# Bucketing both edge keys in one pass ahead of a graph network layer

### Which function is being tuned?

```python
x = x + _L0_gnn_ref(_layernorm(x), L0_gnn_weight, L0_gnn_bias, edge_index, edge_weight)
x = x + _L0_ffn_ref(_layernorm(x)[None], ...)[0]
x = x + _L1_gnn_ref(_layernorm(x), edge_index, L1_gnn_weight, ...)
x = x + _L1_ffn_ref(_layernorm(x)[None], ...)[0]

def _L0_gnn_ref(x, weight, bias, edge_index, edge_weight):
    src, dst = edge_index
    msg = logmap(x[src], x[dst], c) * edge_weight[:, None]
    agg = jax.ops.segment_sum(msg, dst, num_segments=N)
    u = expmap(agg, x, c)
    h = mobius_matvec(weight, u, c)
    ...
```

### What does the change do?

Both keys are handled together. The block number of an edge is computed from its key, and a mask is one comparison of that number with a constant. PE adds the column sums of all 50 masks into one bank (`count_blocks`), each into a partition of its own, by a shifted window of a table `spread`. One scan over the bank then gives running counts for all blocks of both keys, and a matmul with a table `earlier` gives their starts. For each mask two matmuls into one bank give the rank of every edge (`ranks`), and a predicated copy takes it where the mask is one (`positions`). The items come from one small matmul per key. New tables are built on POOL. The layer norm runs between the block starts and the ranks on DVE; ACT squares each block with an accumulating output into PSUM and makes the first bf16 part. The split, the bias and the first `local_nodes0` are reordered.

```diff
+            for k in range(2):
+                for off in range(2):
+                    step(pool.affine_select(out=of_block[:, k, :, :], in_=of_block[:, k, :, :], compare_op=ALU.not_equal,
+                                            fill=1.0, base=-64 * k - 32 * off, pattern=[[-1, NB], [0, EP]],
+                                            channel_multiplier=1))
+            pool.nop(nofuse=True).then_inc(S["tables_built"], 1)
...
-                        pe.matmul(a[:, 0:EC], ones_b[:, :], r, start=True, stop=True)
-                        pe.matmul(b[0:EP, 0:EC], before[:, :], r, start=True, stop=True).then_inc(S["rank_mm"], 1)
...
+            def count_blocks():
+
+                pe.wait_ge(S["consts"], 1)
+                pe.wait_ge(S["tables_built"], 1)
+                for which in range(2):
+                    for h in range(NB):
+                        if h % CH == 0:
+                            pe.wait_ge(S["hot_ready"], which * NC + h // CH + 1)
+                        at_row = 88 - 64 * which - h
+                        mm = pe.matmul(bank[7][0:KEYS, 0:EC], spread[:, at_row:at_row + KEYS], hot_all[:, which, h, :],
+                                       start=(which == 0 and h == 0), stop=(which == 1 and h == NB - 1))
+                mm.then_inc(S["totals_mm"], 1)
...
+            def ranks():
+
+                pe.wait_ge(S["ranks_ready"], 1)
+                for v in range(2 * NB):
+                    which, h = v % 2, v // 2
+                    if v >= 4:
+                        pe.wait_ge(S["rank_free"], v - 3)
+                    pe.matmul(bank[v % 4][0:EP, 0:EC], before[:, :], hot_all[:, which, h, :], start=True, stop=False)
+                    pe.matmul(bank[v % 4][0:EP, 0:EC], of_block[:, which, h, :], seen_parts, start=False, stop=True)\
+                        .then_inc(S["rank_mm"], 1)
...
-            serve(lambda: act.activation(tmp3, X, ACT.Square))
-            act.wait_ge(S["table0_ready"], 1)
+            for b in range(NB):
...
+                act.activation(bank[6 + b % 4 // 2][0:BN, b % 2 * D:(b % 2 + 1) * D], rows[:, b, 0:D], ACT.Square,
+                               accum_out=rows[:, b, D:D + 1]).then_inc(S["squared"], 1)
+            act.wait_ge(S["squared"], NB)
             act.dma_start(table0.rearrange("(b p) f -> p b f", p=BN), rows[:, :, 0:S0]).then_inc(S["table0_written"], 16)
+            copy(parts0[0].rearrange("p (b f) -> p b f", f=SP)[:, :, 0:S0], rows[:, :, 0:S0]).then_inc(S["part0_ready"], 1)
...
+            def block_masks():
+
+                do(ts(blk_i.bitcast(I32), keys, 1.0 / BN, 0.5 / BN - 0.5, ALU.mult, ALU.add))
+                do(dve.tensor_copy(blk_f, blk_i.bitcast(I32)))
+                do(stt(blk_d, blk_f, -float(BN), keys, ALU.mult, ALU.add))
+                ts(blk_up, blk_d, float(BN), None, ALU.is_ge)
+                do(ts(blk_down, blk_d, 0.0, None, ALU.is_lt))
+                do(tt(blk_f, blk_f, blk_up, ALU.add))
+                do(tt(block_no, blk_f, blk_down, ALU.subtract))
+                for which in range(2):
+                    for h in range(NB):
+                        ins = ts(hot_all[:, which, h, :], block_no[:, which * EC:(which + 1) * EC], float(h), None, ALU.is_equal)
+                        if h % CH == CH - 1:
+                            ins.then_inc(S["hot_ready"], 1)
...
+            def block_starts():
+
+                dve.wait_ge(S["totals_mm"], 1)
+                do(dve.tensor_tensor_scan(seen_t, bank[7][0:KEYS, 0:EC], ones_row[0:KEYS, :], 0.0, ALU.add, ALU.mult))
...
+            def positions():
+
+                dve.memset(places[0], 0.0)
+                do(dve.memset(places[1], 0.0))
+                for v in range(2 * NB):
+                    which, h = v % 2, v // 2
+                    dve.wait_ge(S["rank_mm"], v + 1)
+                    if v >= 2:
+                        dve.wait_ge(S["rank_free"], v - 1)
+                    dve.copy_predicated(places[which], hot_all[:, which, h, :].bitcast(U16), bank[v % 4][0:EP, 0:EC])                        .then_inc(S["rank_free"], 1)
+                dve.wait_ge(S["rank_free"], 2 * NB)
+                for which in range(2):
+                    dve.tensor_copy(pos[which][:, :], places[which]).then_inc(S["pos_ready"], 1)
+                dve.wait_ge(S["pos_ready"], 2)
+                dve.memset(marks[:, 19:20], 0.0).then_inc(S["items_ready"], 2)
+
+            block_masks()
+            order_check()
+            payloads()
+            block_starts()
...
+            items(0)
+            items(1)
+            positions()
+            dve.wait_ge(S["squared"], NB)
             do(dve.tensor_copy(sc[15][:, :], rows[:, :, D]))
...
-            do(dve.tensor_copy(part[0], rest))
+            dve.wait_ge(S["part0_ready"], 1)
+            do(tt(part[1], rest, part[0], ALU.subtract))
+            local_nodes0(0, 0, 0)
+            local_nodes0(1, 1, 0)
             dve.wait_ge(S["table0_written"], 16)
             do(tt(rest, rest, part[0], ALU.subtract))
-            do(dve.tensor_copy(part[1], rest))
-            do(tt(rest, rest, part[1], ALU.subtract))
-            do(dve.tensor_copy(part[2], rest))
-            dve.memset(rest, 0.0).then_inc(S["parts_ready"], 1)
+            dve.wait_ge(S["w_turned"], 2)
+            tt(part[2], rest, part[1], ALU.subtract).then_inc(S["parts_ready"], 1)
             dve.wait_ge(S["parts_ready"], 1)
-            local_nodes0(0, 0, 0)
-            local_nodes0(1, 1, 0)
+            do(dve.memset(rest, 0.0))
+            ball_of_bias()
```

More of the change, by code:

```diff
@@ L11 @@
 I32 = mybir.dt.int32
+U16 = mybir.dt.uint16
 D = 256
@@ L37 @@
 TU = 6
+KEYS = 96 + NB
 SC = 8
@@ L63 @@
 SERIES_BELOW = 0.04
-START = {"rank_free": 3, "hot_n_ready": 1, "xT_act": 1,
+START = {"hot_n_ready": 1, "xT_act": 1,
          "xT_dve": 1, "read_act": 1, "read_dve": 1, "stage_turned": 1,
@@ L191, in gnn_moe_kernel @@
         ones_row = sb("ones_row", [128, EC])
-        bounds = sb("bounds", [128, NB + 1])
         item_no = sb("item_no", [128, NI])
@@ L201, in gnn_moe_kernel @@
         pos = [sb("pos0", [EP, EC], I32), sb("pos1", [EP, EC], I32)]
-        ends = sb("ends", [128, NB + 1])
-        blk = [sb(f"blk{i}", [128, NB + 1]) for i in range(5)]
         pool_mark = sb("pool_mark", [1, 2])
         marks = sb("marks", [128, 20])
-        blk_i = [sb(f"blk_i{i}", [128, NB], I32) for i in range(2)]
         item_base = [sb(f"item_base{i}", [128, NI]) for i in range(2)]
@@ L212, in gnn_moe_kernel, with cut_tmp @@
         stage_pay = [sb(f"stage_pay{i}", [EP, SC * 4]) for i in range(2)]
-        junk_b = tmp_all[:, 0:D]
+        junk_b = tmp_all[:, NB * D - D:NB * D]
+        prep_at = [D]
+        def cut_tmp(n, dt=F32):
+            v = tmp_all[0:KEYS, prep_at[0]:prep_at[0] + n]
+            prep_at[0] += n
+            assert prep_at[0] <= NB * D - D
+            return v if dt is F32 else v.bitcast(dt)
+        of_block = cut_tmp(NB * EP, BF16).rearrange("p (w h n) -> p w h n", w=2, h=NB)
+        spread = tmp_all[0:EP, prep_at[0]:prep_at[0] + 106].bitcast(BF16)
+        prep_at[0] += 106
+        earlier = cut_tmp(128)
+        own_key = cut_tmp(2 * 128).rearrange("p (w n) -> p w n", w=2)
+        seen_t, seen_i, seen_f, seen_hi = cut_tmp(EC), cut_tmp(EC, I32), cut_tmp(EC), cut_tmp(EC)
+        seen_parts = cut_tmp(EC // 2, BF16)
+        items_ge = cut_tmp(2 * NI)
+        cnt_have, base_past, past_step = cut_tmp(2), cut_tmp(2), cut_tmp(2)
+        have_i = [cut_tmp(1, I32) for _ in range(2)]
         misplaced = sb("misplaced", [EP, 1])
@@ L233, in gnn_moe_kernel @@
         src_i, dst_i, w_e = cut(EC, EP, I32), cut(EC, EP, I32), cut(EC, EP)
[L234 to L240, removed]
+        keys = cut(2 * EC, EP)
+        key = [keys[:, 0:EC], keys[:, EC:2 * EC]]
+        pos_f = cut(EC, EP)
+        block_no = cut(EC, EP, BF16)
+        places = [pos_f, block_no.bitcast(F32)]
+        hot_all = cut(2 * NB * EC // 2, EP, BF16).rearrange("p (w h t) -> p w h t", w=2, h=NB)
+        later_hot = work[0:EP, at[0] - NB * EC // 2:at[0]]
+        blk_i, blk_f, blk_d, blk_up, blk_down = (later_hot[:, i * 2 * EC:(i + 1) * 2 * EC] for i in range(5))
         at[0] = 0
@@ L524, in _ @@
             pool.memset(ones_b[:, :], 1.0)
-            pool.iota(bounds[:, :], [[BN, NB + 1]], base=0, channel_multiplier=0, allow_small_or_imprecise_dtypes=True)
             pool.iota(item_no[:, :], [[1, NI]], base=0, channel_multiplier=0, allow_small_or_imprecise_dtypes=True)
@@ L544, in _, with step @@
             pool.tensor_copy(ident_b[:, :], ident[:, :]).then_inc(S["consts"], 1)
+            built = Count(7)
+            def step(ins):
+                ins.then_inc(S["cleared"], 1)
+                pool.wait_ge(S["cleared"], built.next())
+            pool.memset(spread, 0.0)
+            pool.memset(earlier, 0.0)
+            pool.memset(own_key, 0.0)
+            step(pool.memset(of_block, 0.0))
+            for off in range(2):
```

(143 more changed lines are left out.)

4 lines of the change are left out of this document (2 added, 2 removed).

### What did one profiled run look like?

One profiled execution on the slowest core, in us unless ns is written; L12 is line 12 of the kernel. 1 busy time (PEld: TensorE's weight loads), 2 busy tenths in 40 slices (PEclk: granted clock), 3 DMA queues, 4 the chain that ended last, 5 costly groups with the idle time before them and its releaser, 6 DMA issues.

```text
span 3085.8 us, 44812 instructions
## 1 busy us (share of the span) xinstructions
PE 1719.9 (56%) x9332; PEld 1237.9 (40%) x9333; DVE 2115.0 (69%) x8007; ACT 878.7 (28%) x2898; POOL 1679.8 (54%) x1576
## 2 busy tenths in 40 slices
PE   1110066676666666141288951677777777774382
PEld 0000044554554544130165530555555555553351
DVE  5888578878888867868722252877877877888342
ACT  0000053433443433111122100344345344442110
POOL 0000456555555545888877776666656656650234
PEclk8555588888888878565587865888888888886596
DMA  3000223333333267300000003333223223762153
GB/s 83 10 0 1 66 74 81 77 81 79 78 81 79 76 70 70 98 2 2 2 3 2 3 3 83 89 79 80 78 76 83 77 75 81 79 73 56 31 172 115
DMA packets 164179, 188.81 MB, mean 61 GB/s; under 512 B 89142, under 2 KB 130592, under 8 KB 163961
## 3 DMA queue, kind: packets, MB, share of 16 engines
q0 software_dynamic: 66816, 141.22, 22.8%
q1 hardware_dynamic: 83702, 31.43, 4.2%
q10 hardware_dynamic: 13444, 13.93, 1.4%
HBM read 156.49 MB, written 28.88 MB: 60 GB/s over the span
## 4 chain that ended last, share of the span: by engine, by line
DVE 39%; PE 25%; issue 21%; DVEq 5%; DMA 4%; POOL 3%; ACT 2%; SPq 2%; POOLq 0%; ACTq 0%
PE bank L694 6%; DVE work L1568 5%; PE bank L730 3%; PE bank L875 3%; DVE work L1547 2%; PE bank L838 2%; DVE acc_all L1578 2%; DVE work L1291 2%; SPq L373 1%; POOL work L574 1%; DVE bank L1423 1%; DVE work L1423 1%; DVE work L1502 1%; PE bank L965 1%; PE bank L908 1%
## 5 line engine op out<-in xcount | busy, mean ns | idle before, releaser
L574 POOL DMA_INDIRECT work<-table_gnn,work x496 | 501.5, 1011 | 723.3 <-DMA table_gnn<-rows 344.2
L559 POOL DMA_INDIRECT edges_by_src<-stage_pay,stage_pos x400 | 537.5, 1344 | 122.0 <-issue 115.6
L1568 DVE TENSOR_REDUCE work<-bank 125x4 f32<-125x512 f32 x496 | 305.4, 684 | 123.6 <-PE bank L778 123.6
L730 PE MATMUL bank<-work 128*125 128x257 f32 x992 | 304.6, 474 | 101.0 <-DVE work L1502 101.0
L1033 ACT ACTIVATE work<-bank 128x1 f32<-128x1 f32 (+5 forms) x675 | 162.3, 280 | 599.0 <-PE bank L758 199.6
L713 PE MATMUL bank<-acc_all,work 125*128 x992 | 224.5, 325 | 139.2 <-DVE work L1423 129.9
L730 PEld LDWEIGHTS bank<-work 128*125 128x125 f32 x992 | 231.9, 240 | 173.8 <-DVE work L1502 126.0
L598 POOL DMA_INDIRECT rows<-table_gnn,work x176 | 191.1, 1086 | 132.5 <-PE bank L694 65.6
L598 POOL DMA_INDIRECT tmp_all<-table_gnn,work x160 | 181.3, 1133 | 98.5 <-issue 50.0
L1423 DVE CUSTOM_DVE_ANT_0 bank<-work,bank 128x256 f32<-128x256 f32 x496 | 211.8, 427 | 28.0 <-ACT work L1033 17.4
L598 POOL DMA_INDIRECT work<-table_gnn,work x160 | 179.4, 1122 | 92.9 <-PE bank L694 48.6
(11 more groups left out here) (469 smaller groups left out, 4145.3 us busy)
## 6 DMA issues: line engine op xcount, KB each, us to landing
work<-table_gnn,work POOLq DMA_INDIRECT x656
x_by_expert<-work ACTq DMA_DIRECT2D x1, 7168.0 KB, 24.9
tmp_all<-x_by_expert SPq DMA_DIRECT2D x14, 512.0 KB, 5.0
y_by_expert<-work SPq DMA_DIRECT2D x14, 512.0 KB, 3.2
edges_by_src<-stage_pay,stage_pos POOLq DMA_INDIRECT x400, 2.6
table_gnn<-rows ACTq DMA_DIRECT2D x1, 3295.9 KB
table_gnn<-rows ACTq DMA_DIRECT2D x1, 3137.2 KB
x_rows<-in_x_dram SPq DMA_DIRECT2D x1, 3125.0 KB
```

The source lines that it names most:

```text
L559: pool.indirect_dma_start(out=buckets[which], out_offset=bass.IndirectOffsetOnAxis(ap=stage_pos[par][:, c:c + 1], axis=0), in_=stage_pay[p ...
L574: pool.indirect_dma_start(out=far0[slot][:, j, 0:S0], out_offset=None, in_=table0, in_offset=bass.IndirectOffsetOnAxis(ap=ebuf0[slot].bitc ...
L730: mm = pe.matmul(bank[6 + k][0:BN, 0:S0], hot_w[:, j, :], far0[slot][:, j, 0:S0], start=(jj == 0), stop=(jj == SUB - 1))
L1568: dve.tensor_reduce(tile_max[slot % 2][:, j, :], bank[(slot * T1 + j) % 3][0:BN, :].rearrange("p (h e) -> p h e", h=H), AX.X, ALU.max).the ...
```

### How long did it take before?

| quantity | value |
|---|---|
| time, median of 3 | 3091.78 us (3084.05 to 3094.86) |
| profiled execution, its own time | 3087.6 us |
| its span | 3085.8 us |
| mean granted TensorE clock | 0.753 of full speed |
| DVE busy | 2115.0 us, 69% of the span |
| PE busy | 1719.9 us, 56% |
| POOL busy | 1679.8 us, 54% |
| ACT busy | 878.7 us, 28% |
| share of DVE in the chain that ended last | 39% |

### What happened to the run time?

Change in run time: -7.6%.

The changed kernel took 2857.64 us (median of 4 runs, 2849.17 to 2866.14) where the kernel before took 3091.98 us (median of 4). The ratio is 0.9236, 95% interval 0.9215 to 0.9256, so 234 us less.

What follows compares the result with a forecast made beforehand. DVE was taken to bound the start up to layer 0's first dot product: 156 us against 383.35, 227 us less, taken as 220 after allowances, so 3092 - 220 = 2872 us, range 2850 to 2905.

Steps and rivals of the forecast that it cites:

- VectorE sets the pace up to the first dot product of layer 0: Start of the kernel: DVE sets the pace, the first dot product of layer 0 starting only at 383.35 us before.
- nothing of the edge loop runs earlier: Before layer 0's first dot product, at 383.35 us in the old kernel, no part of that loop was said to run.
- what the start gains reaches the end: Edge loop, DVE busy eight tenths: whatever the start gains should reach the end, 227 us before allowances, 220 taken.
- The danger that it named: Layer 0's loop: PE's granted clock stays at 0.5, adding up to 306 us, ending at 3178; chance of slower 0.01.
- The table's write: After the layer norm: starts near 84 us, takes 32 us as before, now hidden beside the predicated copies.
- it listed only passes as removed: Bucketing on DVE: removed are 50 scans of 1.05 us and about 150 further passes; one scan stays.
- The forecast's sum: Timeline up to the dot products: they begin near 156 us against 383.35, which is 227 us less.
- Block numbers and masks were to end near 26 us: Start of bucketing: block numbers about 5 us, 50 narrow bf16 masks 0.2 us each, from keys at 10 us.
- slow table building: POOL's new tables at the start: a more likely, smaller miss, adding 10 to 20 us.
- Counting: PE's count of 50 masks, also waiting for POOL's tables: about 0.4 us each, done near 48 us.
- The predicated copies: Ranks, after items at 82 us: 50 copies from PSUM at 0.6 to 0.7 us, ending near 117 us.
- The 7 us allowed for handshakes and table building: Whole start: a few us allowed for handshakes and POOL's table building, taking the 227 us gain down to 220.

### Why was the prediction right, and which of its sizes were off?

The time fell from 3092 to 2858 us; the forecast was 2872 us, from 2850 to 2905. The main cause is the work that VectorE did for every block mask ahead of the first edge loop. Before, each of 50 masks cost a chain of a scan, a copy and three further passes, 3.5 us per mask and 174.2 us in all; after, one predicated copy per mask takes 0.5 us, 24.9 us in all. With a scan, a product and an addition put back in place of each copy, 112 us instead of 25, the kernel took 2930.7 us, 70 us more. With five passes per mask back, 152 us instead of 25, and also the old order of bucketing and layer norm and the old place of the weights' transposes, it took 3031.7 us: 169 us of the 234 were back. Put back alone, that order cost 14 us and that place 22 us.

The other 65 us were not put back, so their parts are only read from the two timelines up to the first dot product. The chain per mask was heavier before than the one put back (174 us against 152). The items came from four passes of 3.4 us per key and now come from a small matmul (block starts and items 35.3 us before, 11.8 after). The sums of the squares and the first bf16 part went from VectorE to ScalarE (the stretch behind bucketing and norm took 80 us before, and 61 us in that last kernel, which has the old order but keeps this change). Block numbers and masks took 33.6 us and take 25.0.

**What bounds the start.** The forecast said that VectorE sets the pace up to the first dot product of layer 0. Right: that dot product moved from 383.35 to 143.06 us. With the three costs put back together it moved back by 169.8 us, where 167 were expected from the passes' durations and from the other two put back alone. The forecast also said that nothing of the edge loop runs before it, and that overlooks the gathers: GpSimd started them 34.4 us ahead of the first dot product before the change, and 26.7 us after.

**What reaches the end.** The forecast took it that what the start gains reaches the end. Nearly: 240.3 us at the first dot product were 234.4 us of the profiled spans. The edge loop of layer 0, from first to last dot product, took 860.9 us instead of 855.9, and its dot products waited 18.9 us for gathered rows instead of 8.6. These are single executions, and four of the changed kernel lay between 2849 and 2866 us, so the 5 us may be chance. The shorter lead of the gathers is not shown to be a reason, and other runs speak against it: with the old order back the lead was 24.3 us and the loop took 857.8 us, and with three passes per mask back the lead was 26.4 us and the loop 852.5 us.

**The danger that it named.** TensorE's granted clock was to stay at 0.5 through layer 0's loop at worst, and add up to 306 us. It did not: it was 0.82 of full speed in that loop before and after the change.

**The table's write.** The forecast hid its 32 us beside the predicated copies. Right: with the bucketing put ahead of the layer norm again VectorE waited 19.3 us for the write, the first dot product came 19.7 us later, and the kernel took 2877.3 us, 14 us more.

**A wait that the forecast did not name.** Before, VectorE stood idle for 23.3 us because TensorE first waited for weights that the bucketing does not need. The forecast gave the new timeline in absolute times, so the gain was in its sum, but it listed only passes as removed, and left out the copy of 0.15 us per mask among them. With the transposes of the weights put back ahead of the counting, that wait was 20.9 us and the kernel took 2887.6 us, 22 us more.

**Sizes that were off.** The forecast's sum put the first dot product at 156 us, and it came at 143; errors of both signs lie in that, and that they partly cancel is luck. Block numbers and masks were to end near 26 us and ended at 36.7. The block numbers took 13.7 us instead of 5, since three passes of 0.6 to 1.0 us took 3.4 to 3.7 us beside GpSimd's table building. The masks took 0.23 us each on average where 0.2 was estimated: the first was held up for 2.97 us beside the last of GpSimd's selects, and the other 49 followed every 0.17 us. The forecast had named slow table building, at 10 to 20 us, among its more likely misses. With GpSimd's large table built later the masks ended 13.1 us sooner, but the first dot product came only 4.3 us sooner, since the layer norm was then held up in their place.

The errors the other way were larger. Counting was put at 0.4 us per mask and done near 48 us; it took 11.0 us for 50, 0.22 us each, and was done at 40.1, behind the order check and payloads, so that VectorE did not wait for it. The first 15 of these matmuls came every 0.33 us, and the other 35 every 0.17 us, from 34.0 us on, where the granted clock reads 1.0, the upper of the two levels (2.4 GHz). In the kernel before, at mean granted clocks of 0.50 to 0.57, near the lower level of 1.2 GHz, the two rank matmuls of a mask had mostly stood 0.30 to 0.33 us apart. The predicated copies were put at 0.6 to 0.7 us each and follow one another every 0.50 us: their 0.584 us durations overlap where nothing chains one to the next. They ended near 98.6 us where 117 was expected, which is 8 us of an earlier start and 10 us of shorter copies. Behind them the forecast was short: from there to the first dot product 44.5 us passed instead of 39, with the wait for the payload's store and the first items in it. The 7 us allowed for handshakes and table building were not needed.

**The masks' price** was worth little of the gain: with the block numbers, 33.6 us became 25.0. The Trainium skill, "VectorE: DVE Perf Modes", section "The perf-mode tier table", rates a tensor-scalar operation on bf16 in SBUF four times as fast as the base rate and an fp32 tensor-tensor operation at that base rate. The trace agrees in direction: undisturbed, 50 masks of 125x400 took 8.74 us, 0.175 each, against 0.575 for a product or addition of that size.

### What carries over to other kernels?

Where a serial chain on one engine stands ahead of every loop, what is taken out of it arrives at the end nearly whole (here 234 us of 240, and 70 of the 83.5 us that three passes per mask were worth at the loop's start); count the passes per element set, chained waits included, before counting bytes. Look at what an engine was waiting for before its first use: an in-order queue can hold the critical consumer behind a load it does not need. When a stage shrinks, look for the DMA that it used to hide; here the payload's store of 11.2 us surfaced as a 9 us wait. Building tables on GpSimd beside VectorE is not free either: here it cost VectorE 13 us, and moving it moved most of the cost.

### What did the runs show of the hardware?

VectorE passes were held up for the length of whole GpSimd instructions. While four selects ran on GpSimd, 3.2 to 3.6 us each, a VectorE scalar operation of 0.58 us took 3.42 us, an addition and a subtraction took 3.69 and 3.70 us, and a mask took 2.97 us. With those selects moved to a later time, where they took 3.03 us each, the addition and the subtraction took 0.99 us and the mask 0.26, and three passes of 25 elements that then ran beside the selects took 1.41, 2.90 and 2.92 us instead of 0.2. A memset of 5.30 us on GpSimd did the same: the three small scalar operations that met it took 2.35, 2.21 and 2.18 us, all until its end, and 0.23, 0.15 and 0.24 us when it stood elsewhere. The 25 layer-norm statistics passes beside the moved memset and selects kept their 8.26 us in all. The Trainium skill, "SBUF — State Buffer", section "SBUF: two separate sides", describes the port pair that VectorE and GpSimd share as "an **exclusive lock**, not a bandwidth split", held for a whole instruction, and names VectorE's two-port modes and, against a GpSimd operation that reads SBUF, its operations on two SBUF inputs as those that need it. The stretched passes, scalar operations and ones on two SBUF inputs, agree with that, and the unstretched statistics, of one fp32 input, do not contradict it.

The other direction shows too. GpSimd issued a gather every 1.25 us undisturbed, 0.95 us each, but the two that ran beside the subtractions of 6.84 and 6.86 us on VectorE, with two fp32 inputs in SBUF, took 6.52 and 6.58 us:

```profile
117.90 6.84 DVE L1715 TENSOR_TENSOR rows<-rows,acc_all 125x6425 f32<-125x6425 f32 x1
...
119.04 6.52 POOL L616 DMA_INDIRECT work<-table_gnn,work  x1 [0.31 <-issue]
...
124.78 6.86 DVE L1717 TENSOR_TENSOR tmp_all<-rows,acc_all 125x6425 bf16<-125x6425 f32 x1
125.86 6.58 POOL L616 DMA_INDIRECT work<-table_gnn,work  x1 [0.30 <-issue]
```

In the kernel before, the first two gathers took 9.55 and 10.26 us, each beside such a subtraction of 6.85 us and a cast of 3.64 us. So how many gathers are out when the loop starts is set in part by VectorE's own preparation.
